# A graph kernel: indices named directly, attention written out in a mixed order, clears conditional

### What is the reference?

```python
h = relu(layernorm(x))
q, k, v = h @ Wq.T + bq, h @ Wk.T + bk, h @ Wv.T + bv        # per head
scores = einsum('ehd,ehd->eh', q[src], k[dst]) / sqrt(32)
probs = segment_softmax(scores, dst)
x = x + segment_sum(v[src] * probs, dst) @ Wo.T + bo
h = relu(layernorm(x));  g = h;  g[0] = mask_embed
for i in range(3):
    agg = segment_sum(g[src], dst) / deg
    z = batchnorm(agg @ Wl[i] + b[i] + g @ Wr[i])
    g = (relu(z) if i < 2 else z) + g
return x + g
```

### What does the change do?

1. `attend` and `link_layers` hand columns of the resident index tables to the indirect DMAs, instead of copying four columns to a small tile first; the sources' numbers land directly in `src_at`, which is preset once.
2. `attend` is written out for all 40 quads. Their order is 10 to 13, then each of 0 to 9 followed by two quads of one link, then the last six.
3. Five buffers of link rows instead of four.
4. The clears of the row buffers move from GpSimd to VectorE, with a semaphore step per buffer (in `settle` too).
5. Clearings of semaphores on the general path run only if that path does.

```diff
-def clear_signals(nc, signals):
+def clear_signals(nc, signals, con=None):
     with nc.Block() as block:
-        @block.gpsimd
-        def _(pool):
+        def clear(pool):
             for s in signals:
                 pool.sem_clear(s)
+        if con is None:
+            block.gpsimd(clear)
+        else:
+            where(block.gpsimd, con, False)(clear)
...
@@ prepare, vector
+            V.memset(con["src_at"][:], SKIP)
...
@@ attend
+    ones, twos, more = list(range(pl.linked[1], NA)), list(range(pl.linked[2], pl.linked[1])), list(range(pl.linked[2]))
+    order, ones = ones[:4], ones[4:]
+    for q in more + twos:
+        order, ones = order + [q] + ones[:2], ones[2:]
+    order += ones
+    quads = [Quad(pl, order, q) for q in range(NA)]
+    MAXR, LX = pl.max_deg, 5
...
-            for j in range(4):
-                G.memset(xl[j][:], 0.0)
-                ins = G.memset(xo[j][:], 0.0)
-            ins.then_inc(clear, 1)
-            pool.wait_ge(clear, 1)
...
-                G.tensor_copy(oid[quad.q4][:], con["node"][:, bass.ds(quad.q * QT, QT)]).then_inc(own_set, 1)
-                pool.wait_ge(own_set, quad.q + 1)
-                pool.sem_inc(passed, 1)
+                if quad.q < 4:
+                    pool.wait_ge(xo_clear, quad.q + 1)
                 for t in range(QT):
...
-                        in_offset=bass.IndirectOffsetOnAxis(ap=oid[quad.q4][:, t:t + 1], axis=0),
+                        in_offset=bass.IndirectOffsetOnAxis(ap=con["node"][:, at:at + 1], axis=0),
...
             def sources(g):
-                if later(g.l_turn):
-                    pool.wait_ge(link_in[g.l4], 64 * g.l_turn)
-                    pool.wait_ge(src_kept, g.l - 3)
-                G.tensor_copy(eid[g.l4][:], con["edge_at"][:, bass.ds(column(g.quad, g.r), QT)])
-                G.memset(gid[g.l4][:], SKIP).then_inc(ids_set, 1)
-                pool.wait_ge(ids_set, g.l + 1)
...
+                for at in range(g.at, g.at + QT):
+                    G.indirect_dma_start(
+                        out=con["src_at"][:, at:at + 1], out_offset=None, in_=src_rows,
+                        in_offset=bass.IndirectOffsetOnAxis(ap=con["edge_at"][:, at:at + 1], axis=0),
...
+                back = links_on(g, -LX)
...
-                G.tensor_copy(con["src_at"][:, bass.ds(column(g.quad, g.r), QT)], gid[g.l4][:]).then_inc(src_kept, 1)
...
-            over(pl, pool, step, NA)
+            for quad in quads:
+                step(quad)
...
+            V.memset(xo[0][:], 0.0).then_inc(xo_clear, 1)
+            for j in range(LX):
+                V.memset(xl[j][:], 0.0).then_inc(xl_clear, 1)
+                if 0 < j < 4:
+                    V.memset(xo[j][:], 0.0).then_inc(xo_clear, 1)
...
@@ scores
-                V.tensor_copy(hide[:], con["hide"][:, bass.ds(at, QT)])
...
-                V.tensor_tensor(mine, mine, hide[:].to_broadcast([P, QT, H]), ALU.add).then_inc(score_ready, 1)
+                V.tensor_tensor(mine, mine, con["hide"][:, g.at:g.at + QT].to_broadcast([P, QT, H]), ALU.add).then_inc(score_ready, 1)
...
@@ settle
-            for j in range(RING):
-                ins = G.memset(xs[j][:], 0.0)
...
@@ settle, vector
-            dve.wait_ge(clear, 1)
+            for j in range(RING):
+                V.memset(xs[j][:], 0.0).then_inc(clear, 1)
...
@@ link_layers
-                    G.tensor_copy(rid[s % RS][:], con["row_at"][:, at:at + QT]).then_inc(id_set, 1)
-                    pool.wait_ge(id_set, s + 1)
...
-                            in_offset=bass.IndirectOffsetOnAxis(ap=rid[s % RS][:, t:t + 1], axis=0),
+                            in_offset=bass.IndirectOffsetOnAxis(ap=con["row_at"][:, at + t:at + t + 1], axis=0),
...
-                G.tensor_copy(oid[q.n4][:], con["node"][:, q.q * QT:(q.q + 1) * QT]).then_inc(out_set, 1)
-                pool.wait_ge(out_set, q.i + 1)
...
-                        out=out[:, :], out_offset=bass.IndirectOffsetOnAxis(ap=oid[q.n4][:, t:t + 1], axis=0),
+                        out=out[:, :], out_offset=bass.IndirectOffsetOnAxis(ap=con["node"][:, q.q * QT + t:q.q * QT + t + 1], axis=0),
...
@@ the ten clearings of the general path
-    clear_signals(nc, signals)
+    clear_signals(nc, signals, con)
```

More of the change, by code:

```diff
@@ L704, with __init__ @@
 class Quad:
[L708 to L718, removed]
+    def __init__(self, pl, order, q):
+        self.pl, self.order, self.q, self.at = pl, order, q, order[q]
+        self.R = pl.rounds(self.at)
+        self.q4, self.q2 = q % 4, q % 2
+        before = [pl.rounds(j) for j in order[:q]]
+        self.s, self.l = sum(before) + q, sum(before)
+        self.adds = sum(max(r - 1, 0) for r in before)
     def __add__(self, k):
-        if self.turn is None and not 0 <= self.at + k < self.end:
-            return None
-        return Quad(self.pl, self.at + k, self.end, self.turn)
+        return Quad(self.pl, self.order, self.q + k) if 0 <= self.q + k < len(self.order) else None
     def sets(self):
@@ L731, in __init__ @@
     def __init__(self, quad, r):
-        self.quad, self.r = quad, r
-        self.s, self.s2, self.s4 = quad.s + r, (quad.s4 + r) % 2, (quad.s4 + r) % 4
+        self.quad, self.r, self.s = quad, r, quad.s + r
+        self.s2, self.s4 = self.s % 2, self.s % 4
         if r:
-            self.l, self.l4 = quad.l + r - 1, (quad.l4 + r - 1) % 4
-            self.l_turn = self.l // 4 if quad.turn is None else quad.l_turn
+            self.l, self.at = quad.l + r - 1, quad.pl.column(quad.at, r)
     def __add__(self, k):
@@ L746, in __add__ @@
         return None if quad is None else RowSet(quad, r)
[L749 to L765, removed]
 def later(count):
@@ L780, in attend @@
     NA = pl.linked[0]
-    MAXR = pl.max_deg
+    ones, twos, more = list(range(pl.linked[1], NA)), list(range(pl.linked[2], pl.linked[1])), list(range(pl.linked[2]))
[5 more added lines that the diff above has]
+    MAXR, LX = pl.max_deg, 5
     src_rows = src.rearrange("(e o) -> e o", o=1)
@@ L795, in own_sem @@
             return nc.alloc_semaphore("att_" + n)
-        xo, xl = [sb(f"xo{j}", [P, QT, D]) for j in range(4)], [sb(f"xl{j}", [P, QT, D]) for j in range(4)]
-        oid, eid, gid = ([sb(f"{n}{j}", [P, QT], I32) for j in range(4)] for n in ("oid", "eid", "gid"))
+        xo, xl = [sb(f"xo{j}", [P, QT, D]) for j in range(4)], [sb(f"xl{j}", [P, QT, D]) for j in range(LX)]
         st, mv = sb("st", [P, QT, 6]), sb("mv", [P, 4, QT, 2])
@@ L805, in attend @@
         dif_qv = sb("dif_qv", [P, 1 + MAXR, QT, D])
-        sc, hide = [sb(f"sc{u}", [P, MAXR, QH]) for u in range(2)], sb("hide_now", [P, QT])
+        sc = [sb(f"sc{u}", [P, MAXR, QH]) for u in range(2)]
         top, dif, ex = sb("top", [P, QH]), sb("dif", [P, MAXR + 1, QH]), sb("ex", [P, MAXR + 1, QH])
@@ L813, in attend @@
         ps_t, ps_qv, ps_k, ps_p = ([ps(f"{n}{j}") for j in range(2)] for n in ("ps_t", "ps_qv", "ps_k", "ps_p"))
-        own_in, link_in, ids_in = ([own_sem(f"{n}{j}") for j in range(4)] for n in ("own_in", "link_in", "ids_in"))
-        clear, own_set, src_kept, ids_set = sem("clear"), sem("own_set"), sem("src_kept"), sem("ids_set")
+        own_in, ids_in = ([own_sem(f"{n}{j}") for j in range(4)] for n in ("own_in", "ids_in"))
+        link_in, xo_clear, xl_clear = [own_sem(f"link_in{j}") for j in range(LX)], sem("xo_clear"), sem("xl_clear")
         stats, var, std, rs, norm, h_ready = sem("stats"), sem("var"), sem("std"), sem("rs"), sem("norm"), sem("h_ready")
@@ L826, in attend @@
         x1_out, h_out = [sem(f"x1_out{u}") for u in range(2)], [sem(f"h_out{u}") for u in range(2)]
-        passed = sem("passed")
         block = ctx.enter_context(nc.Block())
@@ L841, in rows_of @@
         def rows_of(g):
-            return xl[g.l4] if g.r else xo[g.quad.q4]
+            return xl[g.l % LX] if g.r else xo[g.quad.q4]
         def bank_of(g, t):
@@ L855, in store @@
                 sp.wait_ge(h2_ready, quad.q + 1)
-                sp.dma_start(quad_places(x1_rows, quad.q * pl.QR), x1[quad.q2][:]).then_inc(x1_out[quad.q2], 16)
-                sp.dma_start(quad_places(h_rows, quad.q * pl.QR), ho[quad.q2][:]).then_inc(h_out[quad.q2], 16)
-            over(pl, sp, store, NA)
+                sp.dma_start(quad_places(x1_rows, quad.at * pl.QR), x1[quad.q2][:]).then_inc(x1_out[quad.q2], 16)
+                sp.dma_start(quad_places(h_rows, quad.at * pl.QR), ho[quad.q2][:]).then_inc(h_out[quad.q2], 16)
+            for quad in quads:
+                store(quad)
             for u in range(2):
@@ L865, in _ @@
             G = nc.gpsimd
-            for j in range(4):
-                G.memset(xl[j][:], 0.0)
-                ins = G.memset(xo[j][:], 0.0)
-            ins.then_inc(clear, 1)
-            pool.wait_ge(clear, 1)
             e_bound, n_bound = pool.to_reg(pl.E - 1), pool.to_reg(pl.N - 1)
             def own(quad):
-                back = quad.q - 3
-                if later(back):
-                    pool.wait_ge(x1_ready, back)
```

(85 more changed lines are left out.)

### What did one profiled run look like?

How to read it: one execution, slowest core, us unless ns; L and a number is a source line. 1 busy time by engine, 2 the same in 40 slices (tenths; PEclk the granted TensorE clock), 3 DMA queues, 4 the chain that set the end, 5 groups by cost and what they waited for, 6 DMA issues and landing times. The chain is left out here.

```text
span 4334.9 us, 66446 instructions
## 1 busy us (share of the span) xinstructions
PE 3164.4 (73%) x21327; PEld 2913.7 (67%) x21327; DVE 2771.8 (64%) x6255; ACT 1694.7 (39%) x3450; POOL 2475.8 (57%) x2929
## 2 busy tenths in 40 slices
PE   0004688788888883777679999996798799646662
PEld 0003576677777772556579999996798799646662
DVE  8954877777777775666657777774565565444441
ACT  0012344456566663776622222223343343312220
POOL 0147765345444524555247777766775774677772
PEclk9997888899999996998889999997899899778886
DMA  0010121122222213555456566545665665454451
GB/s 9 3 20 21 58 68 61 59 64 82 86 81 78 78 61 108 204 202 202 178 190 213 205 208 214 203 175 165 193 222 167 191 225 180 160 146 158 163 166 54
DMA packets 212303, 576.63 MB, mean 133 GB/s; under 512 B 68105, under 2 KB 73278, under 8 KB 212074
## 3 DMA queue, kind: packets, MB, share of 16 engines
q1 hardware_dynamic: 114922, 356.67, 22.9%
q0 software_dynamic: 97152, 217.09, 17.6%
HBM read 319.35 MB, written 258.67 MB: 133 GB/s over the span
## 5 line engine op out<-in xcount | busy, mean ns | idle before, releaser
L2100 POOL DMA_INDIRECT link_rows<-h_rows,link_rid x672 | 723.4, 1076 | 199.7 <-issue 153.6
L2190 ACT ACTIVATE link_mean<-link_sm,inv_deg 128x256 f32<-128x256 f32 x480 | 204.9, 497 | 746.7 <-DVE link_sm L2228 746.7
L1925 ACT CAST pass_hT_hi<-pass_h 128x512 fp32r<-128x512 f32 x348 | 204.8, 588 | 528.1 <-PE pass_h L1886 528.1
L1904 PE MATMUL pass_z<-w_hi_s,pass_hT_lo 128*128 128x256 f32 x1392 | 392.5, 282 | 0.0
L1903 PE MATMUL pass_z<-w_lo_s,pass_hT_hi 128*128 128x256 f32 x1392 | 392.1, 282 | 0.0
L1902 PE MATMUL pass_z<-w_hi_s,pass_hT_hi 128*128 128x256 f32 x1392 | 392.1, 282 | 0.0
L1942 DVE TENSOR_TENSOR pass_hT_lo<-pass_h,pass_hT_hi 128x512 fp32r<-128x512 f32 x348 | 240.3, 691 | 229.6 <-ACT pass_hT_hi L1925 229.6
L2233 DVE TENSOR_TENSOR link_hT_lo<-link_h,link_hT_hi 128x512 fp32r<-128x512 f32 x240 | 165.4, 689 | 310.7 <-ACT link_hT_hi L2199 310.6
L2145 PE MATMUL link_a<-ident,link_mean 128*128 128x128 f32 x960 | 158.9, 292 | 276.0 <-ACT link_mean L2190 276.0
L2145 PEld LDWEIGHTS link_a<-ident,link_mean 128*128 128x128 f32 x960 | 119.1, 150 | 285.6 <-ACT link_mean L2190 285.6
L1840 POOL DMA_INDIRECT pass_rid<-node_places,pass_sid x224 | 244.4, 1091 | 102.1 <-issue 55.8
(11 more groups left out here) (411 smaller groups left out, 11044.7 us busy)
## 6 DMA issues: line engine op xcount, KB each, us to landing
link_hs<-h_rows SPq DMA_DIRECT2D x120, 512.0 KB, 5.1
h_rows<-pass_rows SPq DMA_DIRECT2D x116, 512.0 KB, 5.0
h_rows<-link_res SPq DMA_DIRECT2D x80, 512.0 KB, 3.5
x_rows<-lone_x SPq DMA_DIRECT2D x58, 512.0 KB, 2.8
h_rows<-lone_ho SPq DMA_DIRECT2D x58, 512.0 KB, 4.3
pass_rows<-h_rows SPq DMA_DIRECT2D x58, 512.0 KB, 4.5
pass_xs<-x_rows SPq DMA_DIRECT2D x58, 512.0 KB
x_rows<-att_x SPq DMA_DIRECT2D x40, 512.0 KB, 3.5
```

The costliest lines, as they stand in the source:

```text
L1904: ins = nc.tensor.matmul(region, hT_lo[s.i2][j][:, mine], hi[:, c, :], start=False, stop=(t == 1 and c == C - 1))
L2100: G.indirect_dma_start(out=rows[s % RS][:, t, :], out_offset=None, in_=h_rows[q.k][:, :], in_offset=bass.IndirectOffsetOnAxis(ap=rid[s % R ...
```

### How fast was the old version?

| what | value |
|---|---|
| time, median of 3 | 4343.99 us (4343.5 to 4357.2) |
| the profiled execution's own time | 4336.47 us, span 4334.9 us |
| busy: PE / DVE / ACT / POOL | 3164.4 / 2771.8 / 1694.7 / 2475.8 us |
| first gather of attention / its last store issued | 334.9 us / 1654.1 us |
| first gather of the linked layers / their last scatter issued | 2949.7 us / 4265.8 us |
| clearing of row buffers on POOL: attention / lone stage | 7.6 us / 7.2 us |
| POOL copies of indices in the linked layers: L2097 / L2107 | 47.1 us in 168 / 9.6 us in 40 |

### What did the forecast say?

GpSimd was taken to pace attention's heavy quads and the linked layers; 60 (order) + 8 (clearing) + 35 (linked layers) + 10 (tail) + 5 (lone stage) = 118 us gave 4227 us, range 4165 to 4285 us.

### Faster or slower?

New time over old: 0.983, so faster.

| | before | after |
|---|---|---|
| time, median | 4345.36 us (4 runs) | 4272.75 us (4 runs, 4266.19 to 4283.34) |
| ratio | | 0.983, 95% interval 0.9802 to 0.9857 |
| span of the profiled execution | 4334.9 us | 4267.8 us |

The account below looks back on a forecast made before the run.

Parts of the forecast that it names:

- its largest term: Attention: 60 us from light quads between heavy ones and dropped copies, plus 8 us for the starting clearing that leaves GpSimd.
- light quads between heavy ones bring 60 us: Attention, 347 to 757 us: GpSimd gets ahead, TensorE runs at 87%, 345 instead of 410 us; counted as 60.
- Linked layers: GpSimd paces them; dropped copies give about 0.25 us a set, half returned in the first two layers; with scatters 35 us.
- Tail: Behind the last scatter: ten skipped stages and ten clearings; conditional clearings still load the flag and branch, so 10 us.
- Lone stage: The lone stage's clears, moved to VectorE, save 5 us.
- The way to slower: Attention loses 60 us through straight code and a seven-link quad stall, the rest gives 45: 4360 us; slower has chance 0.03.

### Why the forecast came out and its largest term didn't

The kernel became 72.6 us faster (4345.36 to 4272.75 us, ratio 0.983 with 0.9802 to 0.9857). 4227 us were forecast, from 4165 to 4285. The direction held and the range held, but the sum was too large by 46 us: attention brought 23.8 us where 68 were forecast. That the total still lay in the range is in part luck, as the last layer and the tail brought more than their terms.

**The main cause of the gain.** The largest single piece is GpSimd's work in the last linked layer, which it paces: without the copies of indices ahead of its indirect DMAs this layer took 24.8 us less, and with these copies alone put back it took 27.6 us longer. Attention ended 23.8 us earlier, and the tail behind the last scatter, where ten clearings became conditional, took 19.4 us less. The first two linked layers gave 3.1 us and the stage between took 4.1 us more. (All read from the starts of the stages in the traces.)

**Failed step: light quads between heavy ones bring 60 us.** A quad is 512 nodes; a light one needs one set of link rows, a two-link one two sets. The kernel before took the heavy quads first; the change puts two light ones behind each. The forecast held that GpSimd, with 31.0 us of gathers in a two-link quad, kept TensorE at 220 of 280 us there. GpSimd didn't pace these quads. The 31.0 us were the distance of two own-row gathers while the row buffers were still filling; the quads themselves ended 40.9 us apart, as attention's stores show in the same trace. With 3.8 us more of GpSimd work put into each (one execution), they were still 40.9 us apart. What keeps TensorE waiting there are about three waits a quad on ScalarE and VectorE, 2.9, 3.3 and 1.4 us on average, and no gather. In the mixed order a two-link quad takes 41.6 to 43.2 us, and with its two light ones 92.9 us on average, against 93.5 before.

The order is more likely a loss: with the quads from 0 to 39 again and all else of the change kept, the kernel took 4255.79 us (4249.9 to 4258.41), below each of the four times of the change; that is 17 us less by the medians and 11 us by the ratios (0.9805 against 0.983), though their intervals overlap. In the two profiles attention ended 13.8 us earlier in the old order, and the difference is TensorE's clock: it idles 229.4 us in the mixed order and 233.0 in the old one, but is busy 1070.5 us against 1053.1 with the same 5936 matmuls, at a granted clock of 0.90 against 0.92. One profile is a rough measure of this, as the same attention code was busy 1080.5 us and ended 11.2 us later in the profile of another kernel.

**What gave attention its 23.8 us.** All of it is idle time of TensorE, which fell from 253.7 to 229.4 us from 330 us on; its busy time stayed (1070.0 and 1070.5 us). 8.2 us of it lie ahead of the first gather of a quad's own rows: the row buffers are cleared on VectorE, one step per buffer, and two sets of index copies are gone. Part of the rest is the chain through VectorE, which lost a small copy (of the column that hides missing links) and two kinds of semaphore step: with these put back, and the quads from 0 to 39, TensorE idled 15.3 us more, 12.4 us of it in its waits for VectorE's `att_hT_lo`, and attention ended 30.2 us later (22.2 us on the whole kernel). Writing attention out gave nothing: alone it took 4343.55 us, ratio 1.0005.

**The index copies in attention.** The forecast counted them as GpSimd time that returns with the order. Put back with the quads from 0 to 39 they cost 32.7 us on the whole kernel, though TensorE's idle time grew by 3.9 us only; its busy time grew by 50.0 us in the profiled execution, the longest of four. So in that order dropping them is worth having, through the clock (0.87 with them, 0.92 without) and not through GpSimd's pace. The two restorings, 30.2 and 54.0 us of attention by the traces, don't add: the kernel before has both, and its attention is 37.6 us longer than that of the change with the old order. Neither the fifth buffer of link rows nor the clears on VectorE were tried by themselves.

**Linked layers, 35 us forecast, 27.9 measured.** The mechanism was right for the last layer, where gathers and scatters share GpSimd: there it waited for VectorE's results for 34.4 of 588.4 us before and 41.0 of 563.6 after, while VectorE waited about 200 us for gathered rows (213.8 before, 188.9 after). That layer gave 24.8 us where the forecast's terms make 22. The mis-sized term is the first two layers, 3.1 us instead of 13: half of the saving was expected back, and nearly all was. TensorE is the busy one there (649.2 of 727.7 us before, 89%), and GpSimd's wait for the end of a layer grew from 80.2 to 109.2 us over both. With these layers' index copies alone put back the last layer took 27.6 us longer and the first two 2.0 us.

**Tail, 10 us forecast, 19.4 measured.** From the last scatter to the end it is 49.7 us after, 69.1 before (the forecast wrote 65). The ten conditional clearings are all that changed there, and the forecast's 10 us were about half of it: by estimate a clearing together with its block costs 1.9 us more than a flag load that skips it (19.4 / 10). No run isolates this, but all profiles can be read for it: in the five kernels with the condition the tail is 48.6 to 50.3 us, in the three without it 68.1 to 69.1.

**Lone stage, -5 us forecast, +4.1 measured.** GpSimd's first gather came 6.0 us sooner after attention's last store (10.4 instead of 16.4 us). But the first store of the stage came 80.8 us after attention's last instead of 79.6: the gathers weren't what this start waited for. The other 2.9 us arose later in the stage and weren't traced to a cause.

**The way to slower.** The forecast's rival had two parts. Written-out code that feeds TensorE badly cost nothing measurable (4343.55 against 4342.87 us). The mixed order doesn't stall on the seven-link quad either: the first ten quads, which hold it, the three-link one and eight light ones, are done at 764.6 us, and in the old order the same ten would be at about 762.5 (an estimate: the two heavy ones at 557.7, and eight light ones at 25.6 us).

### What carries over to other kernels?

An engine that fills a ring of buffers shows its own rate while the ring fills, not the rate of the kernel. Take the distance of the stage's outputs (here 40.9 us) beside the engine's work in one unit (31.0 us) before a share of idle time is laid to that engine, and look at what the idle engine waited for.

Where TensorE waits once in every unit of work, reckon with its clock too: split a stage's time into TensorE's busy and idle sums. Two versions with the same matmuls and nearly the same waits can differ in busy time (here 1053.1 and 1103.2 us), and a change is best judged with another arrangement of the same work beside it.

Taking instructions off an engine helps where others wait for it nearly all the time (the last layer: 24.8 us) and returns in waits elsewhere (the first two: 3.1 us).

### What did the runs show of the hardware?

The clock that TensorE is granted after a wait isn't decided by the length of the wait alone. After waits of 2.99 us the matmuls ran on at the upper of its two levels (2.4 GHz) in one quad and fell to the lower (1.2 GHz; 0.63 us a matmul of 128x512 instead of 0.40) about 1.2 us after the wait in the next. The Trainium skill, "TensorE: Matmul & The Clock Gate", section "Part 1: The HAM clock gate", says that what watches TensorE's activity runs free of the kernel, so that it depends on the phase where a change falls; the unlike outcomes of like waits agree with it.

The pattern can lock: with the index copies on GpSimd the light quads of the profiled execution, but for the last few, took 27.2 or 27.3 us, each with eleven such slow matmuls; without them they took 25.0 and 26.2 us in turn. It also differs between profiles of the same attention code, which ended at 1629.9 us in one and at 1641.1 in another. Why GpSimd's copies tip it wasn't settled.
